# Two graph-attention layers: four wide mask tiles in the first layer, masks made in fours, last outputs in four PSUM banks

### What is the reference?

```python
seq = (x @ W_seq).reshape(N, H, DH)                      # N = 2048, H = 16, DH = 32
scores = leaky_relu(score1[:, :, None] + score2[:, None, :], 0.2)
attn = softmax(scores + (1.0 - adj)[None] * MASK_VAL, axis=-1)
hidden = einsum('hij,jhd->ihd', attn, seq).reshape(N, 512)
x = layernorm(x + elu(hidden @ W_out + b_out))
# second layer: H = 8, DH = 64, own weights per head, then
enc = transpose(elu(h), (1, 0, 2)).reshape(N, 512)
out = relu(enc @ W1.T + b1); out = relu(out @ W2.T + b2); out = relu(out @ W3.T + b3); out = out @ W4.T + b4
x = layernorm(x + out)
```

### What does the change do?

In the first layer tiles 0 to 3 are whole, not 0 and 1 alone; tile 9 is compared by VectorE alone; first masks are made for four tiles by one instruction (`JOIN` 4; the second layer keeps 2). In a unit the comparison by VectorE now comes ahead of the normalising and building steps. The first masks ahead of the first unit are reordered to match. At the end of the kernel the outputs of tiles 12 to 15 go to four PSUM banks and no longer wait for each other's reading; tiles 12 and 13 are normalised by ScalarE, 14 and 15 singly by VectorE, and their stores wait on their own semaphores.

```diff
-GROUPS2 = (0, 4, 8, 12, 14, 16)
+GROUPS2 = (0, 4, 8, 12, 14, 15, 16)
+LAST_BANKS = (6, 7, 0, 1)
+ON_ACT = (12, 13)
...
-L0 = Layer("l0", 16, 4, ((5, 9, 13), 9), (0, 1), (8, 4), 10, 12)
-L1 = Layer("l1", 8, 4, ((), None), (), (8, 8), 4, 4)
+L0 = Layer("l0", 16, 4, ((5, 9, 13), None), (0, 1, 2, 3), (8, 4), 8, 12, 4)
+L1 = Layer("l1", 8, 4, ((), None), (), (8, 8), 4, 4, 2)
...
-            for g in (3, 4):
+            for g in (3, 4, 5):
                 act.wait_ge(var2_made, g + 1)
                 tiles = slice(*GROUPS2[g:g + 2])
                 nc.scalar.activation(std[:, tiles], std[:, tiles], ACT.Sqrt).then_inc(std2_made, 1)
+                if g == 4:
+                    act.wait_ge(shift_made, 1)
+                    for t in ON_ACT:
+                        nc.scalar.activation(resid[:, t, :], resid[:, t, :], ACT.Identity,
+                                             bias=std[:, t:t + 1], scale=rstd[:, t:t + 1])\
+                            .then_inc(act_out_made, 1)
...
-                    tiles = firsts(lay, t, PAIR).bitcast(u32).rearrange("p (t n) -> p t n", t=PAIR)
+                    tiles = firsts(lay, t, lay.JOIN).bitcast(u32).rearrange("p (t n) -> p t n", t=lay.JOIN)
                     nc.vector.scalar_tensor_tensor(
-                        out=tiles, in0=tiles, scalar=SIGNS, in1=near_pair(lay, s, t).bitcast(u32),
-                        op0=ALU.bitwise_xor, op1=ALU.bitwise_and).then_inc(S[n, "first_made"], PAIR)
+                        out=tiles, in0=tiles, scalar=SIGNS, in1=near_tiles(lay, s, t).bitcast(u32),
+                        op0=ALU.bitwise_xor, op1=ALU.bitwise_and).then_inc(S[n, "first_made"], lay.JOIN)
...
-                    for t in range(lay.EARLY if first else 0, T, PAIR):
+                    for t in range(lay.EARLY if first else 0, T, lay.JOIN):
...
-                        if not first and t in NORM_AT:
-                            normalise(*before, NORM_AT[t])
-                        if t in BUILD_AT and not (last and share >= SB):
-                            build(lay.head(q, share), lay.pack_slot(share), lay.share(s),
-                                  SB * q + (s + 1 + FIRST_SHARES), BUILD_AT.index(t))
-                        for u in range(t + PAIR, t + 2 * PAIR):
+                        for u in range(t + lay.JOIN, t + 2 * lay.JOIN):
                             if u in mine:
                                 compare(q, s, u)
-                        seconds_of(q, s, t)
-                        if not first and t in NORM_BEHIND:
-                            normalise(*before, NORM_BEHIND[t])
+                        for p in range(t, t + lay.JOIN, PAIR):
+                            if not first and p in NORM_AT:
+                                normalise(*before, NORM_AT[p])
+                            if p in BUILD_AT and not (last and share >= SB):
+                                build(lay.head(q, share), lay.pack_slot(share), lay.share(s),
+                                      SB * q + (s + 1 + FIRST_SHARES), BUILD_AT.index(p))
+                            seconds_of(q, s, p)
+                            if not first and p in NORM_BEHIND:
+                                normalise(*before, NORM_BEHIND[p])
...
-            final(12)
             normed(2, std2_made, out_made)
+            final(12)
             final(13)
             variances(3, var2_made, GROUPS2)
             final(14)
+            variances(4, var2_made, GROUPS2)
+
+            moved = slice(ON_ACT[0], ON_ACT[-1] + 1)
+            dve.wait_ge(std2_made, 4)
+            link(nc.vector.reciprocal(rstd[:, moved], std[:, moved]))
+            nc.vector.scalar_tensor_tensor(out=std[:, moved], in0=mv[:, moved, 0], scalar=-1.0, in1=rstd[:, moved],
+                                           op0=ALU.mult, op1=ALU.mult).then_inc(shift_made, 1)
             final(15)
-            variances(4, var2_made, GROUPS2)
-            normed(3, std2_made, out_made, GROUPS2)
+            variances(5, var2_made, GROUPS2)
             normed(4, std2_made, out_made, GROUPS2)
-
+            normed(5, std2_made, out_made, GROUPS2)
...
-            for t in range(12, 16):
-                out_of(t)
+            def last_out(t, k):
+                last = nc.tensor.matmul(psum[:, LAST_BANKS[t - 12], :], h3T[:, k, t % 4 * P:(t % 4 + 1) * P],
+                                        w4_sb[:, k, :], start=(k == 0), stop=(k == 1))
+                if k == 1:
+                    last.then_inc(f_ready, 1)
+
+            pe.wait_ge(h_made, 19)
+            pe.wait_ge(f_read, 12)
+            last_out(12, 0)
+            last_out(13, 0)
+            pe.wait_ge(h_made, 20)
+            last_out(12, 1)
+            last_out(13, 1)
+            for t in (14, 15):
+                for k in range(2):
+                    last_out(t, k)
```

More of the change, by code:

```diff
@@ L51, with __init__ @@
 GROUPS = (0, 4, 8, 12, 16)
-GROUPS2 = (0, 4, 8, 12, 14, 16)
+GROUPS2 = (0, 4, 8, 12, 14, 15, 16)
+LAST_BANKS = (6, 7, 0, 1)
+ON_ACT = (12, 13)
 class Layer:
-    def __init__(self, name, heads, body_units, vector_tiles, whole_tiles, second_slots, early, masked):
+    def __init__(self, name, heads, body_units, vector_tiles, whole_tiles, second_slots, early, masked, join):
         self.name = name
@@ L73, in __init__ @@
         self.whole_tiles = whole_tiles
-        self.EARLY, self.MASKED = early, masked
+        self.EARLY, self.MASKED, self.JOIN = early, masked, join
         self.scalar_tiles = [t for t in range(T) if t not in self.vector_tiles or t == self.shared_tile]
@@ L228, in gat_kernel @@
         out_made = sem("out_made")
+        shift_made = sem("shift_made")
+        act_out_made = sem("act_out_made")
         res_biased = sem("res_biased")
@@ L296, in near, with near_tiles @@
             return near8[:, t, lay.half(s) * lay.W:(lay.half(s) + 1) * lay.W]
-        def near_pair(lay, s, t):
-            return near8[:, t:t + PAIR, lay.half(s) * lay.W:(lay.half(s) + 1) * lay.W]
+        def near_tiles(lay, s, t):
+            return near8[:, t:t + lay.JOIN, lay.half(s) * lay.W:(lay.half(s) + 1) * lay.W]
         def v_bank(lay, t):
@@ L402, in _ @@
                 sp.dma_start(resid[:, t, :], x1_keep[t, :, :]).then_inc(x1_back[t % 2], 16)
-            with sp.Fori(0, T // 2, 1) as q:
+            with sp.Fori(0, ON_ACT[0] // 2, 1) as q:
                 for s in range(2):
@@ L408, in _ @@
                         .then_inc(out_done, 16)
+            for i, t in enumerate(ON_ACT):
+                sp.wait_ge(act_out_made, i + 1)
+                sp.dma_start(out[t, :, :], resid[:, t, :]).then_inc(out_done, 16)
+            for t in range(ON_ACT[-1] + 1, T):
+                sp.wait_ge(out_made, t + 1 - len(ON_ACT))
+                sp.dma_start(out[t, :, :], resid[:, t, :]).then_inc(out_done, 16)
             sp.wait_ge(out_done, 16 * T)
@@ L742, in masks @@
                 def masks(q, s, t):
-                    for u in range(t, t + PAIR):
+                    for u in range(t, t + lay.JOIN):
                         if u in mine:
@@ L747, in masks @@
                             dve.wait_ge(S[n, "compare_made"], SB * len(mine) * q + (len(mine) * s + c + 1))
-                    last = [u for u in range(t, t + PAIR) if u in theirs]
+                    last = [u for u in range(t, t + lay.JOIN) if u in theirs]
                     if last:
@@ L879, in early_masks @@
                     masks(0, 0, t)
-                    seconds_of(0, 0, t)
                 if part == "start":
@@ L886, in attention @@
                     convert_adj(8)
-                    early_masks(0)
                     convert_adj(9)
@@ L890, in attention @@
                     convert_adj(10)
-                    early_masks(2)
+                    early_masks(0)
                     convert_adj(11)
+                    seconds_of(0, 0, 2)
                     convert_adj(12)
+                    convert_adj(13)
+                    dve.wait_ge(adj_made, T - ADJ_SLOTS + 1)
                     early_masks(4)
-                    convert_adj(13)
-                    early_masks(6)
+                    seconds_of(0, 0, 4)
                     convert_adj(14)
                     convert_adj(15)
+                    seconds_of(0, 0, 6)
                     dve.wait_ge(adj_made, T)
                     clear_pad(1)
-                    early_masks(8)
-                    masks(0, 0, 10)
+                    masks(0, 0, 8)
                     first_part(1)
@@ L910, in attention @@
                         early_masks(t)
+                        seconds_of(0, 0, t)
                     first_part(1)
@@ L1013, in final @@
                 dve.wait_ge(res_biased, t + 1)
-                nc.vector.tensor_tensor(resid[:, t, :], psum[:, 7 if s else 6, :], resid[:, t, :], ALU.add)\
+                bank = LAST_BANKS[t - 12] if t >= 12 else 6 + s
+                nc.vector.tensor_tensor(resid[:, t, :], psum[:, bank, :], resid[:, t, :], ALU.add)\
                     .then_inc(f_read, 1)
```

(2 more changed lines are left out.)

### What does the profiler show before the change?

The page is one execution under the profiler, slowest core; times in us unless marked ns, Lnnn a source line. Parts: engine busy times, 40 slices in busy tenths (PEclk is TensorE's granted clock), DMA queues, the critical chain, the costliest instruction groups (busy, mean ns, idle before and its releaser), DMA issues.

```text
span 1048.9 us, 30777 instructions
## 1 busy us (share of the span) xinstructions
PE 1010.2 (96%) x13096; PEld 864.7 (82%) x13096; DVE 858.4 (82%) x1310; ACT 812.0 (77%) x671; POOL 1.6 (0%) x8
## 2 busy tenths in 40 slices
PE   7999999999999999999999989999999999999996
PEld 2359999999999999996554479999999999998542
DVE  4598999999999999996886258887878877777676
ACT  1399999999999999981453389888888888882450
POOL 0000000000000000000000000000000000000000
PEclk9999999999999999999999999999999999999999
DMA  9951111111111111104311121000100001001322
GB/s 350 410 208 43 43 42 43 43 43 42 43 43 43 43 42 43 43 6 150 120 67 53 43 61 42 22 22 22 42 21 22 22 22 42 22 2 64 98 81 80
DMA packets 21269, 70.61 MB, mean 67 GB/s; under 512 B 2864, under 2 KB 3760, under 8 KB 16656
## 3 DMA queue, kind: packets, MB, share of 16 engines
q1 hardware_dynamic: 20432, 67.19, 17.5%
q10 hardware_dynamic: 704, 1.48, 0.4%
HBM read 60.07 MB, written 8.59 MB: 65 GB/s over the span
## 4 chain that ended last, share of the span: by engine, by line
PE 87%; DVE 5%; DMA 4%; ACT 2%; issue 2%; SPq 0%; ACTq 0%; DVEq 0%
PE psum L1112 62%; PE psum L1073 6%; PE psum L1191 5%; PE psum L1103 5%; PE psum L1257 3%; PE psum L1107 2%; PE psum L1234 2%; DMA arena<-adjT 2%; PE psum L1153 2%; DVE num L781 1%; ACT arena L471 1%; DMA arena<-rows 1%; PE psum L1269 1%; PE psum L1263 1%; DMA rows<-arena 1%
## 5 line engine op out<-in xcount | busy, mean ns | idle before, releaser
L1112 PE MATMUL psum<-arena 128*128 128x100 bf16 (+1 forms) x9472 | 692.2, 224 | 3.4 <-DVE arena L731 1.7
L471 ACT ACTIVATE arena<-arena,thr 128x1024 uint8<-128x1024 f32 (+2 forms) x480 | 687.7, 1520 | 9.5 <-DMA arena<-rows 7.4
L1112 PEld LDWEIGHTS psum<-arena 128*128 128x128 fp8e4 x9472 | 640.4, 96 | 6.1 <-issue 5.9
L753 DVE SCALAR_TENSOR_TENSOR arena<-arena,near 128x1024 uint32<-128x1024 uint32 (+1 forms) x256 | 243.6, 954 | 47.7 <-ACT arena L471 47.7
L1112 PE MATMUL psum<-arena,w_proj 128*128 128x100 bf16 x1792 | 172.0, 206 | 0.0
L781 DVE TENSOR_REDUCE num<-psum 128x264 f32<-128x792 f32 (+1 forms) x128 | 120.3, 973 | 33.3 <-PE psum L1112 31.1
L1112 PEld LDWEIGHTS psum<-arena,w_proj 128*128 128x128 fp8e4 x1792 | 125.7, 95 | 0.0
L1073 PE MATMUL psum<-w_proj,feat 128*128 128x512 f32 x256 | 114.5, 602 | 9.7 <-DMA w_proj<-w_seq 7.4
L1073 PEld LDWEIGHTS psum<-w_proj,feat 128*128 128x128 f32 x256 | 48.5, 193 | 68.9 <-issue 57.1
L770 DVE TENSOR_SCALAR arena<-arena 128x512 uint32<-128x512 uint32 (+1 forms) x184 | 92.9, 505 | 14.4 <-PE psum L1112 8.3
L1103 PE MATMUL psum<-arena 128*128 128x200 bf16 x512 | 83.8, 251 | 11.3 <-DVE num L781 11.3
(11 more groups left out here) (79 smaller groups left out, 576.0 us busy)
## 6 DMA issues: line engine op xcount, KB each, us to landing
arena<-adjT SPq DMA_DIRECT2D x16, 1024.0 KB, 9.2
arena<-rows SPq DMA_DIRECT2D x15, 1024.0 KB, 4.7
arena<-rows SPq DMA_DIRECT2D x16, 512.0 KB, 3.7
arena<-x SPq DMA_DIRECT2D x16, 256.0 KB, 2.7
x_keep<-arena SPq DMA_DIRECT2D x16, 256.0 KB, 2.1
arena<-x_keep SPq DMA_DIRECT2D x16, 256.0 KB, 2.7
out<-arena SPq DMA_DIRECT2D x16, 256.0 KB, 2.1
feat<-xT SPq DMA_DIRECT2D x3, 1024.0 KB, 14.0
```

What stands on the lines that cost most here:

```text
L471: nc.scalar.activation(firsts(lay, t).bitcast(u8)[:, part], row(lay, s % 2)[:, part], ACT.Identity, bias=thrv(lay)[:, lay.head(q, s), 0, t ...
L753: nc.vector.scalar_tensor_tensor(out=tiles, in0=tiles, scalar=SIGNS, in1=near_pair(lay, s, t).bitcast(u32), op0=ALU.bitwise_xor, op1=ALU.b ...
L1112: last = nc.tensor.matmul(bank_out(lay, it, m, m + 1), tiles[m][:, at], src[:, m, :], start=(first and i == 0), stop=(t == T - 1), skip_gr ...
```

### How fast was the old version?

| what | value |
|---|---|
| time, median of 3 (lowest to highest) | 1049.15 us (1048.37 to 1049.58) |
| profiled execution: time / span | 1050.67 us / 1048.9 us |
| busy in the span: TensorE, VectorE, ScalarE | 96%, 82%, 77% |
| granted TensorE clock | 0.998 of full |
| 150 to 450 us (first attention): TensorE, VectorE, ScalarE busy | 289.44, 295.51, 300.00 us |
| 650 to 950 us (second attention): the same | 300.00, 238.58, 257.53 us |
| 1010 to 1049 us (last outputs): the same | 29.02, 25.80, 7.40 us |

### What was predicted before the run?

The prediction took TensorE's work to bound the first layer's attention, at 16 x 25.92 = 414.7 us. It summed 1049.15 + 10.2 (attention) - 0.7 (end) + 0.3 (remaining waits) = 1059 us, range 1056 to 1063.

### Did it help?

Run time stayed within half a per cent, up by 0.24%.

The changed kernel takes 1051.47 us (median of 10, 1050.79 to 1053.13) against 1049.24 us (median of 10) before: a ratio of 1.0024, 95% interval 1.0016 to 1.0033, so 2.2 us slower (1.7 to 3.5), not 10 us. Its profiled execution took 1051.46 us with a span of 1049.7 us and a granted clock of 0.999.

A forecast was written before the change was run, and what follows sets the result against it.

The forecast's parts named there:

- waits that the forecast added: Waits said to remain after the change, added as the last term of the sum: +0.3 us.
- TensorE's columns set a floor, and its waits vanish: First layer's attention: two more wide tiles raise TensorE's floor to 414.7 us, and its 13 us of waits vanish.
- The size of +10.2 us: First layer's attention: 23 us of added columns come and 13 us of waits vanish, +10.2 us over 404.5 us.
- VectorE and ScalarE stay below TensorE's pace: First layer's attention: both engines were expected to stay below TensorE's new pace of 25.92 us a unit.
- VectorE's work stays about even: First layer's attention: VectorE saves second masks and fixed cost of mask instructions against a longer comparison of tile 9, about even.
- The end, -0.7 us: End of the kernel: two normalisations leave VectorE's chain, bank waits fall away, small instructions come in; estimated -0.7 us.
- The waits for banks: End of the kernel: waits for banks were to fall away, one part of the -0.7 us there, not sized alone.
- The start gains nothing: Start of the first attention: its first unit already follows a TensorE that never paused, so no gain.
- The strongest way to the other side: Added columns mostly fit TensorE's waits, cheaper starting and ending stages make up the rest: about 1049 us; within 0.2%, chance 0.04.

### Why was the prediction wrong?

The prediction said +10 us: 10.2 us more in the first layer's attention, 0.7 us less at the end. The direction, slower, came true; the size did not: +2.2 us, and 1051.5 us lies below the range. **The main cause of the measured outcome is that the change puts TensorE's own work in the first attention at 25.83 us a unit, above the 25.5 us that a unit had taken on average when VectorE and ScalarE set the pace, and so lengthens that stage from 408.8 to 414.7 us (22 us of added columns less 16 us of waits that vanish); the new end gives 3.3 us of it back.** In the traces the sum is +2.6 us where +9.8 us were forecast: 4.3 us of the miss lie in the attention, 2.6 us in the end, and 0.3 us in waits that the forecast added and that TensorE did not have.

- *TensorE's columns set a floor, and its waits vanish.* Right. Two more wide tiles raise TensorE's work from 24.46 to 25.84 us a unit, 22 us over 16 units, and the changed kernel shows TensorE busy 300 of 300 us. The 16 us of waits that it had before are gone, which leaves 6 us of the 22. With the wide tiles alone added to the kernel before, the attention took 414.5 us and the kernel 1055.4 us.
- *The size of +10.2 us.* This step failed, in two terms. The larger: the end of the old attention was read at 475.7 us, where a reduction starts that the chain shows; but that is the reduction of the first banks, and TensorE's last matmul started at 478.6. The old stage was thus taken 3 us too short, and its waits as 13 us instead of 16. The chain follows what released the next step; in it the stage's later matmuls do not appear. The smaller: the unit was put at 25.92 us, from rounded starts (135 and 45 ns), where it took 25.83; over 16 units that is 1.4 us. By TensorE's own first and last matmuls the stage went from 407.6 to 413.4 us, +5.8 us.
- *VectorE and ScalarE stay below TensorE's pace.* Right, but barely for VectorE. When the added columns were left out of TensorE's products (with them the share of those masks in the second sum) and VectorE's work was kept, the pace fell from 25.83 to 25.5 us only, and the attention from 414.7 to 406.7 us. When tiles 2 and 3 were split again in the changed kernel, VectorE, with one more second mask a unit, paced the units at 26.1 us, and the attention took 414.9 us. So on this stage the columns cost 8.0 us (414.7 against 406.7), and the second mask that the wide tiles spare VectorE is worth 8.2 us (414.9 against 406.7).
- *VectorE's work stays about even.* Right, within 0.2 us: where VectorE set the pace it took 25.33 us a unit in the kernel before and 25.53 us with all of the changed kernel's vector work. Comparing all of tile 9 adds 1.28 - 0.39 = 0.89 us a unit, the merged masks save little (one takes 2.20 us from start to start where two took 1.14 us each: 0.08 us saved, or 0.3 us a unit), and the second mask that falls away is worth 0.6 us. That sum is about nothing, and 0.2 us stay unexplained. What the prediction did not see is what the rest of the first layer's change (tile 9 whole on VectorE, masks in fours, the new order in a unit) does without the wide tiles: VectorE then needs 26.12 us a unit, as much as ScalarE needed before with a shared comparison on top of 13 whole ones (26.08 us). The rest relieves ScalarE and moves about the same load onto VectorE. The length of the attention is 408.8 us with neither part, 414.5 with the wide tiles, 414.9 with the rest and 414.7 with both: either part makes one engine the limit near 26 us, and the second part then costs nothing more. What each piece of the rest does by itself was not measured.
- *The end, -0.7 us.* This step failed too, in its size: it measured -3.3 us in the traces, and the kernel before with the new end alone was 3.1 us faster. What it missed is the wait ahead of tile 12's sum: 2.58 us in which VectorE stood still while a normalisation that was ready, 1.9 us long, was queued behind that sum. Moving it ahead, one swapped line in the kernel before, made it 2.1 us faster (1.3 to 3.0). The prediction counted the instructions taken off VectorE and not the order of those that stayed. Of the rest, with the new end alone in the kernel before, 0.6 us is a VectorE that finishes earlier after the last product with w3 (11.5 us, against 12.1 us with the swap alone), and 0.8 us lies between its last instruction and the end of the span (2.4 against 3.3 us); which part of the new end wins these was not separated. The waits for banks, which the prediction counted as a gain, were worth nothing that shows: TensorE waited 1.15 us for a bank in the kernel before, but VectorE never waited for those products, and with the swap alone they run in one piece of 7.13 us on two banks.
- *The start gains nothing.* Right. The attention began 1.8 us earlier in the changed kernel's profile, but in a second profile of the unchanged kernel it began 2.0 us earlier too.
- *The strongest way to the other side: the columns mostly fit into the waits, the ends make up the rest, about 1049 us.* It got a chance of 0.04 and came nearer than the forecast: 16 of the 22 us did fit into waits, and the end gave 3.3 of the other 6 us back.

For an isolated matmul the Trainium skill ("TensorE: Matmul & The Clock Gate", Back-to-back issue gap) gives a gap of N / 2.4 + 2.5 ns, an estimate of 44.2 ns for 100 columns and 85.8 ns for 200. The changed kernel's trace has 17.28 us / 384 = 45.0 ns for 100, and 25.84 - 17.28 = 8.56 us for a unit's 64 wide products, 133.8 ns each, thus 89 ns for the 200 columns: 1 and 3 ns more than the rule. For a stream of weight loads and matmuls the same section of the Trainium skill has about 81 ns at 128 columns and says that the rule counts too little there. The trace disagrees: every matmul here has its own weight load, and 100 columns take 45.0 ns and 200 take 89, an estimate of 57 ns for 128.

The Trainium skill ("VectorE: DVE Perf Modes", The TRN2 errata) says that a fixed latency is paid once by one large tile and anew by each of many small ones. The sign holds here: a merged mask saves 0.08 us from start to start. The mean durations, 1.22 us each for two and 2.28 us for one, would have promised 0.16 us; the starts give less, because each instruction starts 0.08 us before the one ahead of it has ended.

### What carries over to other kernels?

Where three engines lie within some per cent of each other, as here, moving work from one to another may only change which one is the limit: write down the work per unit of each, from starts of instructions and not from busy shares, and take the largest after the change. Units at the start of the stage can run faster than that, on work made ahead. At the end of a kernel look first for a wait with ready work queued behind it: here moving 1.9 us of ready work into a wait of 2.58 us won 2.1 us, two thirds of what the whole new end won. Take the length of a stage from the first and last instruction of its limiting engine, not from a piece of the chain, and do not read a gain of 1 or 2 us at the start from one profile.

### What did the runs show of the hardware?

VectorE's instructions overlap by about 0.08 us here: the instruction behind a second mask of 0.68 us starts 0.60 us after it, and taking one such mask out shortened the unit by 0.59 us (26.12 to 25.53), not by 0.68. Between 0 and 1010 us the granted clock rounds to 1.00 in every profile (0.997 to 0.999 over the whole span), so the differences in the attention do not come from it. Equal programs repeat the length of the attention to 0.01 us (408.77 and 408.78), whereas its start moves by up to 2 us; in two profiles of the same kernel all of the difference in span, 2.0 us, is the start's.
